# Graph network on one core: the update output of the message stage and the outputs of the second and fourth edge stages computed feature-major with a ScalarE bias and transposed to rows

**Profiler page.** One profiled execution on the slowest core, in us unless ns is written; L12 is line 12 of the kernel. 1 busy time (PEld: TensorE's weight loads), 2 busy tenths in 40 slices (PEclk: granted clock), 3 DMA queues, 4 the chain that ended last, 5 costly groups with the idle time before them and its releaser, 6 DMA issues. The chain is left out here.

```text
span 6295.4 us, 76065 instructions
## 1 busy us (share of the span) xinstructions
PE 5013.5 (80%) x16002; PEld 2762.1 (44%) x16002; DVE 4117.9 (65%) x9516; ACT 3026.3 (48%) x6912; POOL 3360.9 (53%) x3150
## 2 busy tenths in 40 slices
PE   2888879999998699999968888677777577677675
PEld 1656644444443243434334444333333466444443
DVE  4677856777776677777746666588888444355555
ACT  1544445555555466666645555444444222244443
POOL 3877746666662234343322222155554677677776
PEclk9988879999999899999989999899999555576766
DMA  2333334444543455555456666456665666422221
GB/s 56 121 112 113 115 107 87 103 97 98 103 98 64 109 124 124 127 122 126 107 131 155 168 168 162 118 133 146 156 152 132 186 187 188 120 61 63 61 63 47
DMA packets 1344260, 741.28 MB, mean 118 GB/s; under 512 B 1066447, under 2 KB 1069545, under 8 KB 1343936
## 3 DMA queue, kind: packets, MB, share of 16 engines
q1 hardware_dynamic: 1250032, 600.25, 38.8%
q0 software_dynamic: 94080, 139.49, 9.3%
HBM read 520.26 MB, written 222.30 MB: 118 GB/s over the span
## 5 line engine op out<-in xcount | busy, mean ns | idle before, releaser
L534 POOL DMA_INDIRECT edge_sr<-table,edge_s_idx x784 | 820.1, 1046 | 1091.5 <-DMA edge_s_idx<-src_row 825.3
L562 PE MATMUL bank<-dense__hT,ones 128*128 128x512 f32 x1568 | 857.2, 637 | 133.8 <-ACT dense__hT L1194 133.1
L1194 ACT ACTIVATE dense__hT<-dense__z 128x512 f32<-128x512 f32 x784 | 492.4, 628 | 865.2 <-DVE dense__z L1222 861.0
L539 POOL DMA_INDIRECT record<-rank_rec,rank_rank x392 | 415.9, 1061 | 903.4 <-DVE rank_rank L854 808.5
L1222 DVE SCALAR_TENSOR_TENSOR dense__z<-bank,centred_col,dense__xc 128x512 f32<-128x512 f32 x588 | 435.0, 740 | 351.5 <-PE bank L562 347.2
L1197 ACT ACTIVATE dense__inv<-bank,eps 128x512 f32<-128x512 f32 x784 | 529.5, 682 | 226.0 <-PE bank L562 225.6
L562 PEld LDWEIGHTS bank<-dense__hT,ones 128*128 128x128 f32 x1568 | 270.5, 196 | 542.0 <-ACT dense__hT L1194 440.0
L562 PE MATMUL bank<-dense__xT,w_upd_x 128*128 128x512 f32 x392 | 226.9, 662 | 192.0 <-DVE dense__xT L1213 191.8
L534 POOL DMA_INDIRECT msg_sr<-in_x_dram,msg_s_idx x196 | 185.3, 945 | 260.8 <-DMA msg_t_idx<-dst_gather_idx 215.1
L1213 DVE STREAM_TRANSPOSE dense__xT<-dense__xr 128x512 f32<-128x512 f32 x196 | 138.3, 706 | 247.3 <-DMA dense__slot<-slot_of 247.1
L562 PE MATMUL bank<-dense__xc,w_gcn 128*128 128x512 f32 x392 | 223.8, 654 | 92.2 <-DVE dense__xc L1226 90.6
(11 more groups left out here) (350 smaller groups left out, 12972.3 us busy)
## 6 DMA issues: line engine op xcount, KB each, us to landing
dense__xr<-in_x_dram SPq DMA_DIRECT2D x784, 64.0 KB
dense__slot<-slot_of SPq DMA_DIRECT2D x196, 256.0 KB
edge_tr<-table SPq DMA_DIRECT2D x196, 256.0 KB, 2.7
edge_mask<-edge_rows SPq DMA_DIRECT2D x196, 256.0 KB, 3.8
edge_scale<-edge_rows SPq DMA_DIRECT2D x196, 256.0 KB, 4.5
out_dram<-dense__xr SPq DMA_DIRECT2D x780, 64.0 KB
hist_dig<-digit SPq DMA_DIRECT2D x98, 256.0 KB, 3.4
table<-chain_x SPq DMA_DIRECT2D x98, 256.0 KB, 2.1
```

The lines of the kernel that those rows point to most:

```text
L534: pool.indirect_dma_start(out=rows_out, out_offset=None, in_=source, in_offset=bass.IndirectOffsetOnAxis(ap=idx[:, j:j + 1], axis=0)).then ...
L539: pool.indirect_dma_start(out=target, out_offset=bass.IndirectOffsetOnAxis(ap=idx[:, j:j + 1], axis=0), in_=rows_in, in_offset=None, **mor ...
L562: ins = nc.tensor.matmul(target[:], weight[:], xT[:], start=(n == 0), stop=(n == len(terms) - 1))
L1194: ins = nc.scalar.activation(hT[b][:], z[b][:], ACT.Square)
```

**Timings so far.**

| | before |
|---|---|
| time, median of 3 runs | 6279.27 us (6274.27 to 6293.22) |
| profiled execution, its time | 6297.16 us |
| profiled execution, span | 6295.4 us |
| TensorE matmul busy | 5013.5 us (80%), 16002 instructions |
| TensorE weight load busy | 2762.1 us (44%) |
| VectorE busy | 4117.9 us (65%) |
| ScalarE busy | 3026.3 us (48%), 6912 instructions |
| GpSimd busy | 3360.9 us (53%) |
| mean granted TensorE clock | 0.861 |

**Task.**

```python
# message passing
h = relu(concat([x[src], x[dst], edge_attr]) @ W1 + b1)
aggregated = segment_sum(h @ W2 + b2, dst, N)
delta = relu(concat([x, aggregated]) @ U1 + ub1) @ U2 + ub2
y = layernorm(x + delta) * ln_w + ln_b          # x = layernorm(x + y)
# SAGE, two layers
out = (segment_mean(h[src], dst) @ W2_l + b2 + h @ W2_r)     # x = layernorm(x + out)
# GCN, two layers
out = segment_sum(h[row] * norm, col) @ W2 + b2              # x = layernorm(x + out)
```

**Change tried.** The diff:

```diff
--- before.py
+++ after.py
@@ -1263,8 +1263,8 @@
             moments, = tiles(part, "msg", slots, "moments", shape=(J, 2))
             root, = tiles(part, "msg", slots, "root", shape=(J,))
             z, x1 = sr, er
-            PE = Steps(lanes, "pe_done", ["sT", "tT", "eT", "msg_h", "msg", "upd_h", "upd_o"])
-            AC = Steps(lanes, "act_done", ["sT", "tT", "eT", "msg_h", "msg", "upd_h", "ln0_inv", "ln1_inv"])
+            PE = Steps(lanes, "pe_done", ["sT", "tT", "eT", "msg_h", "msg", "upd_h", "upd_o", "upd_rows"])
+            AC = Steps(lanes, "act_done", ["sT", "tT", "eT", "msg_h", "msg", "upd_h", "upd_o", "ln0_inv", "ln1_inv"])
             DV = Steps(lanes, "dve_done", ["agg", "z0", "ln0_stats", "ln0_moments", "ln0_norm", "ln0_w", "ln0_x",
                                            "ln1_stats", "ln1_moments", "ln1_norm"])
             PO = Steps(lanes, "pool_done", ["xb"])
@@ -1329,7 +1329,10 @@
                     ins = features(bank, (W["upd_x"], tT[b]), (W["upd_agg"], agg[b]))
                 elif step == "upd_o":
                     pe.wait_ge(*AC.done("upd_h", k, b))
-                    ins = nodes(bank, "upd_b2", (W["upd_out"], sT[b]))
+                    ins = features(bank, (W["upd_out"], sT[b]))
+                elif step == "upd_rows":
+                    pe.wait_ge(*AC.done("upd_o", k, b))
+                    ins = to_rows(bank, eT[b])
                 ins.then_inc(PE.sem[b], 1)
 
             def act_part(act, step, k, b):
@@ -1340,9 +1343,9 @@
                 act.wait_ge(*PE.done(step, k, b))
                 target, func, bias = {
                     "sT": (sT, ACT.Copy, None), "tT": (tT, ACT.Copy, None), "eT": (eT, ACT.Copy, None),
-                    "msg_h": (sT, ACT.Relu, "msg_b1"), "msg": (eT, ACT.Identity, "msg_b2"),
-                    "upd_h": (sT, ACT.Relu, "upd_b1")}[step]
-                more = {"bias": colb[bias][:]} if bias else {}
+                    "msg_h": (sT, ACT.Relu, colb["msg_b1"][:]), "msg": (eT, ACT.Identity, colb["msg_b2"][:]),
+                    "upd_h": (sT, ACT.Relu, colb["upd_b1"][:]), "upd_o": (eT, ACT.Identity, centred_col[:, 0:1])}[step]
+                more = {} if bias is None else {"bias": bias}
                 nc.scalar.activation(target[b][:], banks[b][:], func, **more).then_inc(AC.sem[b], 1)
 
             def dve_part(dve, step, k, b):
@@ -1353,7 +1356,7 @@
                     ins = nc.vector.tensor_tensor_scan(agg[b][:], mask[b][:], eT[b][:], agg[b - 1][:, GR - 1:GR],
                                                        ALU.mult, ALU.add)
                 elif step == "z0":
-                    dve.wait_ge(*PE.done("upd_o", k, b))
+                    dve.wait_ge(*PE.done("upd_rows", k, b))
                     ins = nc.vector.tensor_tensor(z[b][:], banks[b][:], tr[b][:], ALU.add)
                 elif step in ("ln0_stats", "ln1_stats"):
                     dve.wait_ge(*DV.done("z0" if step == "ln0_stats" else "ln0_x", k, b))
@@ -1376,7 +1379,8 @@
             chain = [("sp", "load", 3), ("pool", "gather", 11), ("pool", "xb", .2), ("pe", "sT", .5), ("act", "sT", .7),
                      ("pe", "tT", .5), ("act", "tT", .7), ("pe", "eT", .5), ("act", "eT", .7), ("pe", "msg_h", 3),
                      ("act", "msg_h", .7), ("pe", "msg", 1.2), ("act", "msg", .7), ("dve", "agg", 1.6),
-                     ("pe", "upd_h", 2), ("act", "upd_h", .7), ("pe", "upd_o", 1.5), ("dve", "z0", 1),
+                     ("pe", "upd_h", 2), ("act", "upd_h", .7), ("pe", "upd_o", 1), ("act", "upd_o", .7),
+                     ("pe", "upd_rows", .6), ("dve", "z0", 1),
                      ("dve", "ln0_stats", 1), ("dve", "ln0_moments", .5),
                      ("act", "ln0_inv", .5), ("dve", "ln0_norm", .8), ("dve", "ln0_w", .8),
                      ("dve", "ln0_x", .8), ("dve", "ln1_stats", 1), ("dve", "ln1_moments", .5), ("act", "ln1_inv", .5),
@@ -1405,9 +1409,9 @@
             source = {1: X1, 2: H1, 3: X2S, 4: H2S}[stage]
             z, squares = tr, tT
             PE = Steps(lanes, "pe_done", ["sT", "tT"] + {
-                1: ["h", "rows"], 2: ["o"], 3: ["h", "rows"], 4: ["o", "sums"]}[stage])
-            AC = Steps(lanes, "act_done", {1: ["tT", "h", "rows"], 2: ["tT", "squares", "inv", "by_dis"], 3: ["h", "rows"],
-                                           4: ["squares", "inv", "ln4_inv", "out"]}[stage])
+                1: ["h", "rows"], 2: ["o", "o_rows"], 3: ["h", "rows"], 4: ["o", "o_rows", "sums"]}[stage])
+            AC = Steps(lanes, "act_done", {1: ["tT", "h", "rows"], 2: ["tT", "o", "squares", "inv", "by_dis"], 3: ["h", "rows"],
+                                           4: ["o", "squares", "inv", "ln4_inv", "out"]}[stage])
             DV = Steps(lanes, "dve_done", {
                 1: ["agg", "mean"],
                 2: ["agg", "mean", "z", "norm"],
@@ -1490,11 +1494,14 @@
                     if stage == 1:
                         ins = features(bank, (W["sage1_l"], v[b]), (W["sage1_r"], tT[b]))
                     elif stage == 2:
-                        ins = nodes(bank, "sage_b2", (W["sage2_l"], v[b]), (W["sage2_r"], tT[b]))
+                        ins = features(bank, (W["sage2_l"], v[b]), (W["sage2_r"], tT[b]))
                     elif stage == 3:
                         ins = features(bank, (W["gcn1"], v[b]))
                     else:
-                        ins = nodes(bank, "gcn_b2", (W["gcn2"], v[b]))
+                        ins = features(bank, (W["gcn2"], v[b]))
+                elif step == "o_rows":
+                    pe.wait_ge(*AC.done("o", k, b))
+                    ins = to_rows(bank, sr[b])
                 elif step == "rows":
                     if gcn:
                         pe.wait_ge(*DV.done("h_scaled", k, b))
@@ -1516,6 +1523,10 @@
                                                    bias=colb["gcn_b1" if gcn else "sage_b1"][:])
                     else:
                         ins = nc.scalar.activation(y[b][:], banks[b][:], ACT.Copy)
+                elif step == "o":
+                    act.wait_ge(*PE.done("o", k, b))
+                    bias = 2 if gcn else 1
+                    ins = nc.scalar.activation(sr[b][:], banks[b][:], ACT.Identity, bias=centred_col[:, bias:bias + 1])
                 elif step == "squares":
                     act.wait_ge(*DV.done("z", k, b))
                     ins = row_squares(squares[b], z[b], sums[b])
@@ -1563,7 +1574,7 @@
                     dve.wait_ge(*AC.done("h", k, b))
                     ins = nc.vector.tensor_tensor(yT[b][:], yT[b][:], scale[b][:], ALU.mult)
                 elif step == "z":
-                    dve.wait_ge(*PE.done("o", k, b))
+                    dve.wait_ge(*PE.done("o_rows", k, b))
                     ins = nc.vector.tensor_tensor(z[b][:], banks[b][:], res[b][:], ALU.add)
                 elif step == "inv_sq":
                     dve.wait_ge(*AC.done("inv", k, b))
@@ -1589,7 +1600,7 @@
                 chain += [("dve", "h_scaled", .8)] if gcn else []
                 chain += [("pe", "rows", .5), ("act", "rows", .7), ("sp", "store", 3)]
             else:
-                chain += [("pe", "o", 2), ("dve", "z", 1), ("act", "squares", 1.3), ("act", "inv", .7)]
+                chain += [("pe", "o", 1), ("act", "o", .7), ("pe", "o_rows", .6), ("dve", "z", 1), ("act", "squares", 1.3), ("act", "inv", .7)]
                 chain += [("dve", "inv_sq", .2), ("dve", "var4", .3)] if stage == 4 else []
                 chain += [("dve", "norm", .8)]
                 chain += [("act", "by_dis", 1), ("sp", "store", 3)] if stage == 2 else [
```

**Outcome.** Change in run time: -0.96%.

The changed kernel takes 6219.35 us (median of 4 runs, 6213.28 to 6236.72) where the kernel before took 6280.7 us beside it: 61 us less, a ratio of 0.9904 with a 95% interval of 0.9879 to 0.993.

The account below looks back on a forecast made before the run. TensorE was taken to bound the message and second edge stages, GpSimd's queue the fourth. Gains of 22, 48 and 0 us sum to 70 us, so 6209 us; the forecast said 6212 us, range 6150 to 6272.

Parts of the forecast that it names:

- Message stage: Message stage: TensorE, 93% busy, is scarce; it saves 0.65 us a group, 32 us, of which 22 us reach the end.
- Second edge stage: Second edge stage: TensorE is scarce; it saves 1.5 us a group, 74 us, of which two thirds, 48 us, count.
- Fourth edge stage: Fourth edge stage: GpSimd's queue, 392 gathers and scatters busy 417 us, holds it; none of TensorE's 32 us comes back.
- The hop to ScalarE and back: All three changed stages: an added ScalarE pass of about 0.6 us a group, 29 us a stage, before the residual addition.
- The rival: Two stages, 98 groups: TensorE waits 1.3 us each for ScalarE, 127 us against 106 saved; 6300 us; chance of slower 0.13.

**Why the prediction was right in its time and wrong in its split.**

The forecast was 6212 us, 6150 to 6272; 6219 us were measured. The whole gain lies in the message stage, which fell from 1146 to 1068 us between the first loads of the stages. The main cause is that TensorE has little slack there and 0.97 us of its time went away in each of the 49 groups; a new order of the other steps, which came with the change, helped it. With the change made there alone the kernel took 0.9875 of its time before; with the change in the two edge stages alone it took 1.004. The forecast had given the message stage 22 us and the second edge stage 48. Two errors cancelled.

- **Message stage: what bounds it was right, the size was too small.** The forecast said that TensorE is what is scarce there; it is busy 93%, and work taken from it came back. The forecast put a saving of 0.65 us on each of 49 groups, because it took the new product and its transposes at their durations, 1.02 and 0.60 us. Matmuls overlap: what they take from the engine is the spacing of their starts, 0.86 and 0.46 us, against 2.29 us for the old product and its bias. The saving is 0.97 us, 47 us in all. And the forecast gave only 22 of its 32 us to the end. With the new products but all other steps in the order that they had before, the stage fell by 58 us, more than the work itself: the periods of 22.4 us, 10 of 44 before, are gone.
- **The order of the other steps was left out.** The change lists more time for its three steps than for the old one, and from these durations the order of all steps on all engines is computed; the forecast's sum has no term for it. With the new order and the old products the message stage grew by 58 us, with a wait of 1.74 us for a ScalarE copy in each group. With both it ended 78 us below before, 20 us under the new products in the old order, with every period at 19.7 us. In the changed kernel the wait for the copy is 0.26 to 0.36 us. Work and order don't add up. Why the shorter product lets that copy come nearly in time was not isolated.
- **Second edge stage: this is the step that failed.** The forecast said that TensorE is what is scarce there, because it was busy 712 of 830 us and no other engine more than 516. So it gave two thirds of a saving of 74 us, 48 us, to the end. At the spacing of starts the saving was even 97 us, and next to none of it came. But 86% busy, with waits all through the stage, is not a bound. With the new products in the old order the stage took 871 us, where the old ones took 875 and 881: TensorE was busy 71 us less, for 4 to 10 us. Putting some 84 us back by computing the product twice cost the kernel 3 us by the ratios, uncertain by some 20, and the stage 26 us in the one trace. Letting the transposition of a dense tile start without waiting for a list that it does not read took 33 and 37 us out of the neighbouring stages, with no work removed, and 17 us out of this one, little more than two traces of one code differ by. The freed time became waits: in 600 us the first transposition of a dense tile waited 82 us for its loads, 46 before, and the matmuls behind it 39 us, 10 before. That less TensorE work did not shorten the stage is shown; that the loads and the rest of a slot's way from load to store set its pace is what the waits suggest, and which link does it stays open.
- **And the new order costs there.** The new products took 871 us in the old order, 895 and 908 us in the new one (two traces, two chips), which is how the change in the edge stages alone came to be slower. With the old products the new order took 886 us, no clear loss. In the new order TensorE's matmuls wait 28 us in the stage for VectorE before the output product, and in the old one not at all; that row is a part of the cost, not shown to be all of it.
- **Fourth edge stage: right that nothing comes back.** It took 551 us after 553, in all runs 548 to 554. The reason given, that GpSimd's queue of 392 gathers and scatters sets it, fits but was not tested.
- **The hop to ScalarE and back was rightly held to be cheap.** The rival was that TensorE would stand before the transposes for ScalarE by 1.3 us a group. Its matmuls stood 1.3 us in all in the message stage, and 17.6 us in the second edge stage, 0.36 us a group.

The Trainium skill, "Perfetto Trace Analysis", section "Identifying the Most-Contended Engine", advises to optimize the engine of highest occupancy first, and warns in the same section that the busy share of matmuls is no good measure of how near TensorE is to its limit. Here the advice points to TensorE in both stages, and only one answered: at 93% less work shortened the stage, at 86% it did not, which fits the warning.

**What to carry to other kernels.**

A busy share tells what a stage could be bound by; whether it is, the waits of that engine tell. Where they repeat behind the same load, less work on the engine may only make the waits longer. Look then for a wait for something that is not yet needed: letting one step start without it was worth 1.8% here, more than the 1% of the whole change. Cost a matmul by the distance to the next start. Where the order of steps is computed from listed durations, a change of a step is a change of the order everywhere: measure the two apart.

**What the runs showed of the hardware.**

- **The granted clock fell where TensorE waited more.** In the message stage it is 0.99 before and after. In the second edge stage less TensorE work came with a lower granted clock: 0.91 in 600 us after the change, against 0.96 before, and again 0.96 with the product computed twice. Its busy time fell by 50 us there, where the work taken away is 97 us at the spacing of starts; how much of the rest is the clock's was not measured apart. After waits of 2.64 and 2.18 us (at 3603.10 and 3613.29 us of the kernel after) a pair of matmuls took 2.07 and 2.05 us where others take 1.02, twice as long, as the lower of the two levels, 1.2 GHz, is half of 2.4. The Trainium skill, "TensorE: Matmul & The Clock Gate", section "HAM oscillation — how this bites in real kernels", describes an engine that falls back to the slow clock when it waits for loads; the trace agrees, as the first of these two waits stood behind the load of a dense tile.
- **A strided stationary operand loads slowly.** The trace before has 329 ns for a weight load whose 128 columns are taken from a tile with a step of four float32, as the old products do, and 189 ns for the same size from a weight tile whose columns lie side by side. For transposes it is 206 to 209 ns with the step and 141 ns without. So a node-major product of one term took 1.97 us (8 matmuls, 1527.90 to 1529.87) and the feature-major one of the same arithmetic 0.86 us; how much of this the stride makes was not measured apart.
